# The vectors' tile reordered from group-quarter-feature to quarter-feature-group in a recommendation model's kernel

**Trace summary.** How to read it: one execution, slowest core, us unless ns; L and a number is a source line. 1 busy time by engine, 2 the same in 40 slices (tenths; PEclk the granted TensorE clock), 3 DMA queues, 4 the chain that set the end, 5 groups by cost and what they waited for, 6 DMA issues and landing times.

```text
span 575.2 us, 8963 instructions
## 1 busy us (share of the span) xinstructions
PE 527.1 (92%) x3192; PEld 443.0 (77%) x3192; DVE 264.6 (46%) x541; ACT 229.6 (40%) x507; POOL 405.6 (71%) x423
## 2 busy tenths in 40 slices
PE   1997689999999999999999999999999989999996
PEld 1885568787787879797877878797978878787875
DVE  4985744435353535353443535263443535243432
ACT  4364744423343525334242435343442325343341
POOL 6777877777777777777777777777777777777100
PEclk9999889999999999999999999999999999999999
DMA  7754733333323333333333333332323333333100
GB/s 198 217 134 88 224 53 54 51 52 53 54 50 53 55 50 51 51 53 50 55 50 51 54 50 52 51 51 52 52 50 55 49 53 53 50 55 50 19 2 1
DMA packets 16636, 36.65 MB, mean 64 GB/s; under 512 B 7504, under 2 KB 7760, under 8 KB 16624
## 3 DMA queue, kind: packets, MB, share of 16 engines
q0 software_dynamic: 13312, 27.29, 29.5%
q1 hardware_dynamic: 3312, 9.20, 5.4%
HBM read 36.46 MB, written 0.01 MB: 63 GB/s over the span
## 4 chain that ended last, share of the span: by engine, by line
PE 56%; POOL 22%; issue 10%; DVE 6%; ACT 2%; DMA 1%; SPq 1%; POOLq 1%; DVEq 0%; ACTq 0%
PE banks L641 35%; POOL ring L341 22%; PE banks L717 13%; PE turned L651 5%; PE banks L726 3%; DVE weighed L547 1%; DVE hidden L544 1%; DVE flat_b L610 1%; DMA staged<-bot_w 1%; ACT vecs L416 1%; ACT z L453 1%; DVE z L615 1%; PE banks L692 1%; DMA ring<-tables,row_now 0%; SPq L310 0%
## 5 line engine op out<-in xcount | busy, mean ns | idle before, releaser
L341 POOL DMA_INDIRECT ring<-tables,row_now x416 | 404.4, 972 | 129.2 <-issue 123.1
L641 PE MATMUL banks<-w_top,z 128*128 128x512 f32 x768 | 196.4, 402 | 15.7 <-DVE z L615 9.2
L641 PEld LDWEIGHTS banks<-w_top,z 128*128 128x128 f32 x768 | 139.7, 190 | 45.4 <-issue 11.2
L717 PE MATMUL banks<-vecs 128*123 128x104 f32 x1024 | 115.6, 271 | 2.1 <-ACT vecs L416 1.3
L717 PEld LDWEIGHTS banks<-vecs 128*123 128x123 f32 x1024 | 112.7, 188 | 6.2 <-issue 5.9
L387 ACT ACTIVATE vecs<-turned 128x512 f32<-128x512 f32 (+1 forms) x56 | 56.5, 1008 | 113.6 <-PE turned L651 113.3
L597 DVE COPY dots<-banks 32x208 f32<-32x208 f32 (+1 forms) x128 | 67.4, 526 | 67.4 <-PE banks L717 66.1
L434 ACT ACTIVATE dots<-banks 32x208 f32<-32x208 f32 x128 | 67.7, 529 | 69.1 <-PE banks L717 68.2
L534 DVE COPY vecs<-turned 128x512 f32<-128x512 f32 (+1 forms) x56 | 56.1, 1002 | 61.8 <-PE turned L651 61.5
L651 PE MATMUL turned<-ident,ring 128*128 128x128 f32 x416 | 62.4, 274 | 2.8 <-DMA ring<-tables,row_now 2.8
L651 PEld LDWEIGHTS turned<-ident,ring 128*128 128x128 f32 x416 | 50.2, 142 | 10.6 <-DMA ring<-tables,row_now 3.5
(11 more groups left out here) (56 smaller groups left out, 321.8 us busy)
## 6 DMA issues: line engine op xcount, KB each, us to landing
ring<-tables,row_now POOLq DMA_INDIRECT x416, 3.4
staged<-top_w SPq DMA_DIRECT2D x12, 512.0 KB, 4.2
staged<-dense SPq DMA_DIRECT2D x6, 128.0 KB, 3.9
staged<-bot_w SPq DMA_DIRECT2D x1, 512.0 KB, 5.6
b_rows<-top_b SPq DMA_DIRECT2D x1, 512.0 KB
w_rows<-top_w SPq DMA_DIRECT2D x1, 512.0 KB
staged<-bot_w SPq DMA_DIRECT2D x3, 64.0 KB, 2.2
rows<-indices SPq DMA_DIRECT2D x1, 182.0 KB, 2.4
```

The lines of the kernel that those rows point to most:

```text
L341: nc.gpsimd.indirect_dma_start(out=ring[:, f, :], out_offset=None, in_=table_rows, in_offset=bass.IndirectOffsetOnAxis(ap=row_now[h][:, f: ...
L641: ins = nc.tensor.matmul(dst, w, v, start=first and k == 0, stop=last and k == len(terms) - 1)
L717: last = nc.tensor.matmul(dot_banks[n][0:DOT_ROWS, g // 4, g % 4 * P:g % 4 * P + 4 * TABLES], group.rearrange("p q f -> p (q f)")[:, 0:DOT ...
```

**Timings so far.**

| what | before |
|---|---|
| time, median of 3 runs | 578.47 us (577.23 to 578.62) |
| the profiled execution | 577.0 us, span 575.2 us |
| busy share of the span: PE, PEld, DVE, ACT, POOL | 92%, 77%, 46%, 40%, 71% |
| chain that ended last | PE 56%, POOL 22%, issue 10%, DVE 6% |
| start of two tiles' dot steps, one after the other, on PE | 282.16 and 313.91 us |
| PE's waits between 100 and 540 us | DVE z 6.9, ACT z 6.0, DVE flat_b 3.8, gather DMA 2.8 us |
| first and last gather on POOL start | 4.7 and 534.6 us |

**Computes.**

```python
x = relu(dense_x @ bot_w0.T + bot_b0)
x = relu(x @ bot_w1.T + bot_b1)
x = relu(x @ bot_w2.T + bot_b2)
ly = vmap(lambda W, idx: W[idx])(emb_W, lS_i)          # 26 tables of 12500 x 128
T = concatenate([x[:, None, :], transpose(ly, (1, 0, 2))], axis=1)
Z = einsum('bid,bjd->bij', T, T)                        # 27 x 27 per sample
R = concatenate([x, Z[:, _LI, _LJ]], axis=1)            # strictly lower triangle
z = relu(R @ top_w0.T + top_b0)
z = relu(z @ top_w1.T + top_b1)
p = sigmoid(z @ top_w2.T + top_b2)                      # batch 2048
```

**Change tried.**

`vecs` is stored as half, quarter, feature, group in place of group, quarter, feature. The evictions from `turned` and of x now write runs of 32 words (they wrote single words 128 words apart); each dot product reads its stationary and its moving columns with a step of 32 words (they were runs of 123 and of 26 words). The evictions from the dot banks go through their elements feature by feature, with the 8 groups innermost: they read PSUM with a step of 128 words and write runs of 8 words into `dots`, where they read runs of 26 words and wrote words 32 apart.

```diff
-        vecs = sb("vecs", [P, GROUPS, 4, PITCH], F32)
+        vecs = sb("vecs", [P, HALVES, 4, PITCH, PITCH], F32)
...
         def vecs_out(tile, u):
             first, count = UNITS[u]
-            groups = vecs[:, PITCH * tile.half:PITCH * tile.half + PITCH, :, 1 + first:1 + first + count]
-            return groups.rearrange("p g q f -> p f q g")
+            return vecs[:, tile.half, :, 1 + first:1 + first + count, :].rearrange("p q f g -> p f q g")
...
         def dots_in(src, q):
             groups = src[32 * q:32 * q + (32 if q < 3 else FEATURES), :, :].rearrange("i b (g c) -> i (b g) c", g=4)
-            return groups[:, :, q * TABLES:(q + 1) * TABLES]
+            return groups[:, :, q * TABLES:(q + 1) * TABLES].rearrange("i g j -> i j g")
 
         def dots_out(n, q):
-            return dots[32 * q:32 * q + (32 if q < 3 else FEATURES), :, 8 * n:8 * n + 8].rearrange("i j g -> i g j")
+            return dots[32 * q:32 * q + (32 if q < 3 else FEATURES), :, 8 * n:8 * n + 8]
...
         def x_in_vecs(tile):
-            return vecs[:, PITCH * tile.half:PITCH * tile.half + PITCH, :, 0].rearrange("p g q -> p q g")
+            return vecs[:, tile.half, :, 0, :]
...
-                nc.vector.memset(vecs[:, :, :, FEATURES:PITCH], 0.0)
+                nc.vector.memset(vecs[:, :, :, FEATURES:PITCH, :], 0.0)
...
             def dot(i, n):
                 for g in range(8):
-                    group = vecs[:, PITCH * i.half + 8 * n + g, :, :]
+                    group = vecs[:, i.half, :, :, 8 * n + g]
                     last = nc.tensor.matmul(
                         dot_banks[n][0:DOT_ROWS, g // 4, g % 4 * P:g % 4 * P + 4 * TABLES],
                         group.rearrange("p q f -> p (q f)")[:, 0:DOT_ROWS], group[:, :, 0:TABLES],
```

**Estimate beforehand.** GpSimd's gathers and TensorE were taken to pace the kernel side by side. 2 us of gather waits and 0.4 us at the end came off 578.5 us, giving 576 us, range 573.5 to 640, with stepped reads costing nothing.

**After the run.** New time over old: 1.232, so slower.

The changed kernel took 712.35 us (median of 4 runs, 709.96 to 717.02) against 578.55 us before: a ratio of 1.232 with a 95% interval of 1.225 to 1.239, 133.8 us slower. The profiled execution has a span of 715.2 us.

A forecast was written before the change was run, and what follows sets the result against it.

The forecast's parts named there:

- Two streams pace the kernel, gathers and TensorE: Whole run: GpSimd's gathers take 32.7 us a tile, TensorE about 31.75 us; GpSimd waited only 3.4 us for TensorE.
- Evictions into the vectors and from the dot banks shorten to about 630 and 350 ns: ScalarE and VectorE evictions: 1070 ns to about 630 into the vectors, 528 to about 350 for the dots.
- They bring about 2.4 us, 2 from gathers that wait less and 0.4 behind the last gather: Gain from shorter evictions: 2 us of GpSimd's 3.4 us wait, plus 0.4 us at the end; 578.5 to 576 us.
- If TensorE reads with steps as fast as it reads runs: Dot products on TensorE: the condition for 576 us, that stepped operand reads cost no more than reads of runs.
- leaves room for slower reads: TensorE's dot records: 110 ns for 104 columns, more than 1 ns a column, was taken as slack for slower reads.
- The slow side: Dot products: reads with a step of 32 words slow TensorE; chance of slower by over 0.3% was 0.38.
- a doubled read: Dot products: stepped reads take twice as long, 110 ns more a record, 7.0 us a tile, 112 us, about 688 us.
- half of that doubling: Dot products: half the added cost of reads that take twice as long, about 630 us.
- that page: Trainium skill, Memory Cachelines: the prediction cited a penalty for SBUF accesses that each fall on another 16-byte line.
- One rival was the clock: Follow-up on runs-only reads: lower granted clock as its own cause would keep records well above 110 ns, time above 600 us.

**Why the prediction was wrong.**

The main cause is TensorE's stepped reads. The dot products read 123 stationary and 104 moving fp32 words with a step of 32, and a dot record's pace went from 107.5 to 241 ns, 133 ns x 1,024 records = 137 us; the kernel became 133.8 us slower. With the rest of the change kept and the operands read as runs (of other words than the products need, as many of them), the kernel took 579.55 us against 578.33 before.

- **Two streams pace the kernel, gathers and TensorE: right.** With the reads as runs and all evictions short, 80 gathers filled 100 us without a wait for TensorE.
- **Evictions into the vectors and from the dot banks shorten to about 630 and 350 ns: right in kind.** In the changed kernel ScalarE's took 598 and 334 ns, VectorE's 689 and 376.
- **They bring about 2.4 us, 2 from gathers that wait less and 0.4 behind the last gather: not borne out.** With all evictions short and TensorE's reads as runs the ratio to before was 1.0017 (1.0001 to 1.0032), and with the dot banks' evictions alone changed 0.9989 (0.9971 to 1.0007). In the first of these, GpSimd's wait for TensorE fell only from 3.4 to 2.1 us in the whole run, and TensorE waited 7.8 us for gathers in place of 2.8: what an engine with time to spare saves becomes waiting.
- **"If TensorE reads with steps as fast as it reads runs": this is the step that failed.** The forecast of 576 us stood on it and put the cost of the steps at nothing. The argument was that a record already took over 1 ns a column, which "leaves room for slower reads". There was none at a step of 32 words: both operands' steps together cost 133 ns a record, the stationary operand's alone 102 (670.15 us), the moving one's alone 72 (639.56 us).
- **The slow side was named, but its cost and the range were too small.** The prediction gave a slower kernel a chance of 0.38, against 0.37 for a faster one, and priced a doubled read at 110 ns more a record and about 688 us; measured are 133 ns and 712 us. The range ended at 640 us, a little above half of that doubling (630 us), and no row of before spoke for half. Where the bad case is a doubling, a range must reach it or leave it out.
- **The size of the step decides, and the forecast had no term for it.** With a step of 2 words for both operands, which takes two words from each 16 bytes, a record took 113 ns; with a step of 4, one word from each 16 bytes, 225 ns. The Trainium skill (Advanced Engine Details and Errata, Memory Cachelines) says that at least two hits on a 16-byte line are needed to hide the latency of the memory; the trace agrees, 113 against 225 ns. The prediction named that page beside its slow case and took none of it into the 576 us. No run here tells the page's rule from a plain limit between steps of 2 and 4 words.

One rival was the clock: the granted clock falls to 0.50 (1.2 GHz) in the changed kernel's dot steps. It is not the main cause. The steps of 16 dot records end 3.86 and 3.84 us apart while the clock granted goes from 1.00 to 0.50, and with a step of 4 words the kernel was 107 us slower at a mean clock of 0.995. It adds something: six matmuls of the top layer that take 1.63 us elsewhere took 2.87 us after one tile's dots. An estimate: in the three runs with one operand's steps of 32 words or with steps of 4 words for both, at a clock of 0.993 to 0.995, the loss was 12 to 13 us smaller than 1,024 times the added time of a record; in the changed kernel it was only 3 us smaller. That leaves some 10 us for the lower clock. TensorE's busy time outside the dot records points the same way, 423.1 us in the changed kernel and 407.8 to 409.2 in those three. Why the loss is smaller than the added time at all is not shown (TensorE's 2.8 us of waits for gathers vanish, which may be a part), nor why the clock fell in this run and not in those.

**What to carry to other kernels.**

A layout serves its writers and its readers; look first which of them is on the path. Here ScalarE and VectorE were idle over half the time and 49 and 36 us of their work were worth nothing, while every added nanosecond of a TensorE record counted 1,024 times. If fp32 operands of a matmul must be read with a step, keep the step at 2 words, which cost no time here (576.55 us, one run) where 4 words did (686.42 us), or leave the scattered access to the eviction. And where a prediction rests on an access pattern that no row shows, give its bad case a range that reaches it.

**What the runs showed of the hardware that was not expected.**

- Steps of ScalarE: an eviction of 512 elements that wrote single words 128 words apart took 1070 ns, and 598 when it wrote runs of 32, so the single words cost 0.92 ns an element more. For 208 elements, reading PSUM with a step of 128 words and writing runs of 8 took 334 ns; reading runs of 26 and writing words 32 apart took 528.
- Steps of 32 words on the two operands of a matmul cost 102 and 72 ns a record alone and 133 together: less than the sum, more than the larger.
- Dot records with steps of 32 words kept their pace at half the granted clock (3.84 us for 16 at 0.50), while top-layer products with runs slowed (six in 2.87 us against 1.63). A window of the kernel after that begins within the slow six (PEclk 0.76), and TensorE's timeline there, with the next six at their usual pace:

```profile
319.40:326.00 6.60, 6.60 (x34) 5.25 (x33) 1.89 (x8) 2.23 (x12) 2.84 (x3) 0.76 0.25 33
```

```profile
319.06 2.87 PE L640 MATMUL banks<-w_top,z 128*128 128x512 f32 x6
...
323.89 1.63 PE L640 MATMUL banks<-w_top,z 128*128 128x512 f32 x6
```
